# Last attention: turned scores two pairs later, augmented queries in a bank of their own, keys and values of all batches made in the last top-k quarter

## What was changed

In the last attention the turned scores lag four pairs (two steps pass without turned scores when it begins, and the program has two more steps at its end); `weighted` and the tails follow. ScalarE copies an augmented query behind the exponential of the step, and gathers a tail's output ahead of it. The augmented queries go to bank 6 instead of bank 5, which the tails use. Keys and values of the last attention for all four batches are made in the steps from 52 on, three steps a batch, in buffers for four batches; before, batch 0 had its turn in steps 53 to 57 and each other batch 16 steps later. The context's statistics go to the start of VectorE's list, the queries of batches 1 to 3 to bank 7 (which the MLP uses), and the queries' buffer is that of the top-k attention.

```diff
-        kl_m = early[:, 0:4096].rearrange("p (i j n) -> p i j n", i=2, j=JJ)
-        ql_z = early[:, 4096:6144].rearrange("p (i j n) -> p i j n", i=2, j=JJ)
+        kl_m = early[:, 0:8192].rearrange("p (i j n) -> p i j n", i=B, j=JJ)
+        ql_z = qc_z
+        NBUF = {"c": 2, "l": B}
...
-        STEPS = 2 * NPAIR + 8
+        STEPS = 2 * NPAIR + 10
+        def turned_pair(u):
+            p = u - 2 if u < NPAIR + 2 else u - 4
+            return p if 0 <= p < 2 * NPAIR and (p < NPAIR) == (u < NPAIR + 2) else None
+        def weighted_quad(u):
+            if u % 2 == 0:
+                return None
+            i = (u - 5) // 2 if u < NPAIR + 5 else (u - 7) // 2
+            return i if 0 <= i < NPAIR and (i < NPAIR // 2) == (u < NPAIR + 5) else None
+        def tail(u, at):
+            tau, k = divmod(u - at - 12, 8)
+            if k == 0 and 0 <= tau < NT:
+                return tau
+            tau, k = divmod(u - at - 14, 8)
+            return tau if k == 0 and NT <= tau < 2 * NT else None
+        def aug_bank(i):
+            return bank[5][:, 0:P] if i < NPAIR // 2 else bank[6][:, 0:P]
+        def last_bank(b):
+            return bank[6] if b == 0 else bank[7]
+        K_AT = 3 * PER_B + 4
...
# ScalarE, in each step u
-                if u % 2 == 0 and 2 <= u <= 2 * NPAIR:
+                if u % 2 == 0 and 2 <= u <= NPAIR:
                     q_augmented(u // 2 - 1)
...
-                if 3 <= u < 2 * NPAIR + 3:
-                    exp_pair(u - 3)
-                if u % 8 == 4 and u > 8:
-                    o_gathered(u // 8 - 1)
-                    o_evicted(u // 8 - 1)
+                if tail(u, 0) is not None and u > NPAIR + 4:
+                    o_gathered(tail(u, 0))
+                if u >= 1 and turned_pair(u - 1) is not None:
+                    exp_pair(turned_pair(u - 1))
+                if u % 2 == 0 and NPAIR + 2 <= u <= 2 * NPAIR:
+                    q_augmented(u // 2 - 1)
+                if tail(u, 0) is not None:
+                    if u <= NPAIR + 4:
+                        o_gathered(tail(u, 0))
+                    o_evicted(tail(u, 0))
+                if b < B and k == 1:
+                    rstd_ctx(b)
...
-                    if k == 5:
-                        ctx_T_out("l", b - 3)
-                    if k == 7:
-                        keys_out("l", b - 3)
-                    if k == 9:
-                        values_out("l", b - 3)
+                if K_AT <= u < K_AT + 3 * B:
+                    c, stage = divmod(u - K_AT, 3)
+                    if stage == 0:
+                        ctx_T_out("l", c)
+                    if stage == 1:
+                        keys_out("l", c)
+                    if stage == 2:
+                        values_out("l", c)
# VectorE
+            dve.wait_ge(ctx_in, 16)
+            for b in range(B):
+                stats_ctx(b)
             for r in range(RG):
                 soft_self(0, r)
...
# TensorE, augment(i)
-                if u % 8 == 5 and u > 8:
+                if u < NPAIR and u % 8 == 5 and u > 8:
                     pe.wait_ge(o_out, u // 8)
-                if u % 8 == 7 and u > 8:
+                if u < NPAIR and u % 8 == 7 and u > 8:
                     pe.wait_ge(x_new, u // 8)
+                if i == NPAIR // 2:
+                    pe.wait_ge(kv["l"]["v_set"], B)
+                mm(aug_bank(i), top[:, jj, :], ident[:], start=True, stop=False)
+                mm(aug_bank(i), ident[:], q, start=False, stop=True).then_inc(aug_mm, 1)
# TensorE, scores_both(u)
-                turned = 0 <= u - 2 < 2 * NPAIR
+                p = turned_pair(u)
...
-                if turned:
-                    marks(u - 2)
+                if p is not None:
+                    marks(p)
```

More of the change, by code:

```diff
@@ L143, in pixart_kernel @@
         qc_z = sb("qc_z", [P, 2, JJ, L])
-        v_ctx = {s: sb(f"v_{s}", [P, 2, KC, H, DV]) for s in ("c", "l")}
+        ql_z = qc_z
+        NBUF = {"c": 2, "l": B}
+        v_ctx = {s: sb(f"v_{s}", [P, NBUF[s], KC, H, DV]) for s in ("c", "l")}
         top_c = sb("top_c", [P, JJ, P])
@@ L300, in _ @@
             g.memset(v_ctx["c"][:], 1.0).then_inc(consts_set, 1)
-            g.memset(v_ctx["l"][:], 1.0).then_inc(consts_set, 1)
             pool.wait_ge(ident_set, 2)
@@ L349, in _ @@
             normed("A", 1)
+            g.memset(v_ctx["l"][:], 1.0).then_inc(consts_set, 1)
             def gated(b):
@@ L372, in _ @@
                 b, k = divmod(u, PER_B)
-                if u % 8 == 4 and u > 8:
-                    o_normed(u // 8 - 1)
+                if tail(u, 0) is not None:
+                    o_normed(tail(u, 0))
                 if b == 0:
@@ L402, in _ @@
                         based(b - 2, 3)
[L403 to L407, removed]
+                if 3 <= b <= 6 and k == 1:
+                    normed("D", b - 3)
+                for c in range(B):
+                    if u == K_AT + 3 * c - 2:
+                        normed_ctx(c)
         @block.scalar
@@ L471, in q_last @@
                 for jj in range(JJ):
-                    s_.activation(ql_z[:, b % 2, jj, :], bank[6][:, L:2 * L], ACT.Identity, scale=zq[:, jj:jj + 1],
+                    s_.activation(ql_z[:, b % 2, jj, :], last_bank(b)[:, L:2 * L], ACT.Identity, scale=zq[:, jj:jj + 1],
                                   bias=b_ql[:, jj:jj + 1]).then_inc(ql_set, 1)
@@ L486, in keys_out @@
                 for jj in range(JJ):
-                    s_.activation((kc_m if s == "c" else kl_m)[:, b % 2, jj, :], kv_bank(s), ACT.Identity,
+                    s_.activation((kc_m if s == "c" else kl_m)[:, b % NBUF[s], jj, :], kv_bank(s), ACT.Identity,
                                   scale=mask4[:, jj:jj + 1],
@@ L492, in values_out @@
                 act.wait_ge(kv[s]["v_mm"], b + 1)
-                s_.activation(v_ctx[s][:, b % 2, :, :, 0:D], kv_bank(s).rearrange("p (c h d) -> p c h d", c=KC, h=H),
+                if s == "l" and b == 0:
+                    act.wait_ge(consts_set, 10)
+                s_.activation(v_ctx[s][:, b % NBUF[s], :, :, 0:D], kv_bank(s).rearrange("p (c h d) -> p c h d", c=KC, h=H),
                               ACT.Copy).then_inc(kv[s]["v_set"], 1)
@@ L539, in q_augmented @@
                 act.wait_ge(aug_mm, i + 1)
-                s_.activation(q_aug[:, i % 2, :], bank[5][:, 0:P], ACT.Copy).then_inc(aug_set, 1)
+                s_.activation(q_aug[:, i % 2, :], aug_bank(i), ACT.Copy).then_inc(aug_set, 1)
             def exp_pair(u):
@@ L580, in _ @@
                     turned_self(b + 1, k - 4)
-                if 3 <= u < 2 * NPAIR + 3:
-                    exp_pair(u - 3)
-                if u % 8 == 4 and u > 8:
-                    o_gathered(u // 8 - 1)
-                    o_evicted(u // 8 - 1)
-                if u % 8 == 6 and u > 8:
-                    o_turned(u // 8 - 1)
+                if tail(u, 0) is not None and u > NPAIR + 4:
[4 more added lines that the diff above has]
+                    q_augmented(u // 2 - 1)
+                if tail(u, 0) is not None:
+                    if u <= NPAIR + 4:
+                        o_gathered(tail(u, 0))
+                    o_evicted(tail(u, 0))
+                if tail(u, 2) is not None:
+                    o_turned(tail(u, 2))
+                if b < B and k == 1:
+                    rstd_ctx(b)
                 if b == 0 and k < 3:
@@ L622, in _ @@
                         rstd("D", b - 3)
[L623 to L626, removed]
+                    if k == (2 if b == 3 else 5):
+                        modulated("D", b - 3, last_bank(b - 3)[:, 0:L])
+                    if k == (3 if b == 3 else 6):
                         q_last(b - 3)
-                    if k == 5:
-                        ctx_T_out("l", b - 3)
-                    if k == 7:
-                        keys_out("l", b - 3)
-                    if k == 9:
-                        values_out("l", b - 3)
+                if K_AT <= u < K_AT + 3 * B:
[6 more added lines that the diff above has]
+                        values_out("l", c)
         @block.vector
@@ L791, in _ @@
                     maxima(u)
-                if u % 8 == 4 and u > 8:
-                    o_reciprocal(u // 8 - 1)
-                if u % 8 == 7 and u > 8:
-                    added(u // 8 - 1)
+                if tail(u, 0) is not None:
+                    o_reciprocal(tail(u, 0))
+                if tail(u, 3) is not None:
+                    added(tail(u, 3))
                 if b < B - 1:
@@ L819, in _ @@
                         stats("D", b - 3)
-                    if k == 1:
-                        stats_ctx(b - 3)
         @block.tensor
@@ L984, in operands @@
                     return qc_z[:, b % 2, jj, qt * P:(qt + 1) * P], kc_m[:, b % 2, jj, :]
-                return ql_z[:, b % 2, jj, qt * P:(qt + 1) * P], kl_m[:, b % 2, jj, :]
+                return ql_z[:, b % 2, jj, qt * P:(qt + 1) * P], kl_m[:, b, jj, :]
             def ready(u):
```

(72 more changed lines are left out.)

## The program it belongs to

```python
# first block, per batch
x = x + self_attn(ln(x)...) * g_msa
scores = einsum('bqhd,bkhd->bhqk', q, k) / sqrt(8)
top_s, top_i = top_k(scores, 16)                 # the top-k attention
attn = softmax(top_s)
x = x + (einsum(attn, gathered v) @ w_co + b_co) * g_mca
x = x + swiglu(ln(x)...) * g_mlp
# second block: the last attention
xq = ada_ln(x, t, Wss_q); xkv = ada_ln(context, t, Wss_kv)
q = xq @ Wq + bq; k, v = split(xkv @ Wkv + bkv)
attn = softmax(einsum('bqhd,bkhd->bhqk', q, k) / sqrt(8))
x = x + (einsum(attn, v) @ Wp + bp)
```

## Baseline

| | |
|---|---|
| time, median of 3 | 686.43 us (684.44 to 688.09) |
| profiled execution, its time | 689.86 us |
| profiled execution, its span | 688.1 us |
| granted TensorE clock, mean | 0.851 |
| TensorE busy | 537.6 us, 78% |
| VectorE busy | 466.9 us, 68% |
| ScalarE busy | 279.6 us, 41% |
| GpSimd busy | 87.8 us, 13% |

### Its profile

How to read it: one execution, slowest core, us unless ns; L and a number is a source line. 1 busy time by engine, 2 the same in 40 slices (tenths; PEclk the granted TensorE clock), 3 DMA queues, 4 the chain that set the end, 5 groups by cost and what they waited for, 6 DMA issues and landing times.

```text
span 688.1 us, 15427 instructions
## 1 busy us (share of the span) xinstructions
PE 537.6 (78%) x6557; PEld 395.4 (57%) x6557; DVE 466.9 (68%) x1123; ACT 279.6 (41%) x511; POOL 87.8 (13%) x137
## 2 busy tenths in 40 slices
PE   2768779768888887887968788888778688777775
PEld 2443456545565655565647566566666576565664
DVE  1426999899799899799898999633453343334440
ACT  1354253323353443343532433345654535534332
POOL 7023400200003000011021010031130002000000
PEclk9855899798699798798886889888998988889995
DMA  8000000000000000000000000000000000000000
GB/s 234 1 0 1 1 1 2 1 1 2 1 1 2 1 1 2 1 2 1 1 1 2 2 1 2 1 2 1 2 5 3 4 6 1 6 1 6 6 5 5
DMA packets 5022, 5.51 MB, mean 8 GB/s; under 512 B 502, under 2 KB 4124, under 8 KB 4956
## 3 DMA queue, kind: packets, MB, share of 16 engines
q1 hardware_dynamic: 4392, 3.42, 1.8%
q0 software_dynamic: 240, 0.85, 0.4%
q10 hardware_dynamic: 324, 0.27, 0.1%
HBM read 4.02 MB, written 0.52 MB: 7 GB/s over the span
## 4 chain that ended last, share of the span: by engine, by line
DVE 35%; PE 28%; issue 25%; ACT 8%; POOL 2%; DMA 1%; SPq 0%; POOLq 0%; DVEq 0%; ACTq 0%
DVE s L748 9%; DVE top_c L744 8%; DVE top L751 7%; DVE s L754 7%; PE wide L1004 5%; PE bank L1079 3%; PE wide L1044 3%; ACT pT L544 3%; PE bank L1090 2%; PE wide L1035 2%; PE wide L1031 1%; PE bank L883 1%; DMA x<-in_x 1%; PE bank L1018 1%; PE bank L1126 1%
## 5 line engine op out<-in xcount | busy, mean ns | idle before, releaser
L544 ACT ACTIVATE pT<-wide 128x1024 f32<-128x1024 f32 x128 | 130.8, 1022 | 115.5 <-PE wide L1044 115.5
L761 DVE TENSOR_REDUCE top_l<-wide 128x1 f32<-128x512 f32 x128 | 82.5, 686 | 112.4 <-PE wide L1004 112.3
L1004 PE MATMUL wide<-kc_m,qc_z 32*128 32x512 f32 x256 | 101.5, 764 | 13.0 <-DVE s L748 10.8
L1004 PE MATMUL wide<-early 32*128 32x512 f32 x256 | 86.3, 734 | 25.0 <-ACT pT L544 25.0
L744 DVE MAX8 top_c<-wide 128x8 f32<-128x512 f32 x128 | 82.6, 689 | 27.6 <-PE wide L1004 27.3
L1044 PE MATMUL wide<-q_aug,kc_m 32*128 32x128 f32 x1024 | 90.2, 322 | 0.0
L748 DVE MATCH_REPLACE8 s<-top_c,wide 128x512 f32<-128x512 f32 x128 | 86.4, 685 | 0.0
L1044 PE MATMUL wide<-q_aug,early 32*128 32x128 f32 x1024 | 85.4, 312 | 1.3 <-ACT pT L544 1.3
L754 DVE MATCH_REPLACE8 s<-top,s 128x512 bf16<-128x512 f32 x128 | 85.9, 682 | 0.0
L751 DVE MAX8 top<-s 128x8 f32<-128x512 f32 x128 | 82.0, 685 | 0.0
L1044 PEld LDWEIGHTS wide<-q_aug,kc_m 32*128 32x128 f32 x1024 | 75.6, 217 | 0.0
(11 more groups left out here) (192 smaller groups left out, 736.7 us busy)
## 6 DMA issues: line engine op xcount, KB each, us to landing
w_cond<-in_L_xcond_w_ada POOLq DMA_DIRECT2D x1, 576.0 KB, 5.5
w_m<-in_L_xcond_w_m SPq DMA_DIRECT2D x1, 512.0 KB, 4.9
x<-in_x SPq DMA_DIRECT2D x1, 256.0 KB, 5.6
w_m<-in_L_xcond_w_m SPq DMA_DIRECT2D x1, 256.0 KB, 5.3
out<-x SPq DMA_DIRECT2D x4, 64.0 KB, 1.6
x<-in_x SPq DMA_DIRECT2D x1, 192.0 KB, 6.5
w_qkv<-in_L_xcond_w_qkv ACTq DMA_DIRECT2D x1, 192.0 KB, 6.4
out<-x SPq DMA_DIRECT2D x4, 48.0 KB, 1.5
```

Of the source, the lines that this page charges most:

```text
L544: s_.activation(pT[:, (u // 2) % 2, u % 2, :], wide[1][:], ACT.Exp, scale=SCALE).then_inc(expd, 1)
L761: v.tensor_reduce(top_l[:, jj, at:at + 1], bank[j], AX_X, ALU.max).then_inc(mx, 1)
L1004: mm(bank[j], q[rows], k[rows], start=True, stop=True).then_inc(sc_mm, 1)
```

## Forecast, written ahead of the run

The prediction took the last attention to be bound by TensorE and ScalarE waiting on each other for each pair. Terms -21 - 12 - 4 + 3 + 6 = -28 us, three quarters taken, about -21: 665 us, between 649 and 680.

## Measured

Change in run time: -7.8%.

| | before | after |
|---|---|---|
| time, median of 4 runs each | 685.43 us (680.63 to 688.09) | 632.10 us (629.63 to 632.87) |
| ratio, 95% interval | | 0.9223 (0.9164 to 0.9282) |
| span of the profiled execution | 688.1 us | 627.9 us |
| granted TensorE clock, mean | 0.851 | 0.886 |
| TensorE busy | 537.6 us, 78% | 510.5 us, 81% |

A forecast was written before the change was run, and what follows sets the result against it.

The forecast's parts named there:

- The loop: Last attention: turned scores to end of exponential, 1.87 and 1.21 us, should both take about 1.21: 21 us less.
- the price of its start: Start of the last attention: the two steps without turned scores should cost about 3 us.
- the gather was put at 4 us: Tails of the last attention: gathering ahead of the exponential should take 4 us of TensorE's 15.1 us wait.
- Keys and values: Three of four makings leave the last attention: estimated 4 us a batch, 12 us less.
- The loss in the last top-k quarter: Last top-k quarter, VectorE the bound, TensorE already busy: three more batches should stall the top-k by some 6 us.
- The deduction of a quarter: Last attention, TensorE taken as over 80% busy: other work exposed, so three quarters of -28 us, about -21 us.

## Review

### Why the gain was twice the forecast

The main cause of the gain is that TensorE waits less for ScalarE in the last attention, by the longer lag with the copy behind the exponential and by the gather ahead of it, and so keeps the clock that it used to lose behind these waits. From the first exponential there to the last, TensorE was idle for 47.0 us and busy for 178.7 in the trace before, at a mean granted clock of 0.89; in the changed kernel idle for 21.6 and busy for 146.0, at 0.97. (Part of the busy time is work on keys and values that the change moved ahead; with that work left there the trace has 20.3 idle and 148.8 busy, at 1.00.) With the lag and the two orders but without the move of the keys and values the kernel took 630.36 us, the whole change 631.57, the kernel before 677.42 and 677.26 beside them.

- **The loop was right, the price of its start was not.** For each pair of heads TensorE writes turned scores, ScalarE exponentiates them, and only then TensorE can write the next. The forecast named this loop and took 0.66 us off each of 32 quads (two pairs), 21 us. The quiet periods, from exponential to exponential, went from 3.12 and 2.43 us to 2.44 and 2.43, 0.68 a quad. With lag and copy put back alone the kernel took 646.01 us, 14.4 more than with them; the forecast had 21 less 3 for the two steps without turned scores, 18. In the traces of these two the last attention differs by 22.8 us from first exponential to last, but with the longer lag its first exponential comes 10.74 us behind the last of the top-k attention, with the shorter 2.43: the start took 8.3 us longer, where 3 were forecast.
- **The step that failed: the gather was put at 4 us.** At a tail, which finishes the output of 128 queries, ScalarE gathers that output and TensorE then transposes it. By gathering ahead of the exponential the forecast took off "some of the 15.1 us that TensorE waits for it", 4 us; 13.1 of them went (the wait is 2.0 us now). With the gather alone put back behind the exponential, the kernel took 647.63 us: 16.1 more than the whole change. Of these, 8.7 are the wait itself (10.7 us against 2.0); the rest is not in that row, and the clock of the two middle quarters of the last attention (0.96 against 1.00) shows where part of it went.
- **What was overlooked: a wait here was paid again in the clock.** Before, after 1.77 us without work at a tail, TensorE's granted clock fell from 1.00 to 0.50 and stayed there for six microseconds of full work; the third quarter of the last attention (16 of its 64 pairs) had a mean of 0.85. Twelve unused matmuls in such waits made the kernel before faster, 667.86 us against 677.42 (ratio 0.9842, 0.9750 to 0.9933), with a mean clock of 1.00 in that quarter, and took 2.8 us from that tail's two periods (5.58 and 4.24 to 3.93 and 3.11 us). Of the causes that were named only the clock explains less time with more work. The forecast took waits at their face value. The Trainium skill ("TensorE: Matmul & The Clock Gate", section "What's actually happening") tells that the array runs at 1.2 GHz unless activity releases it to 2.4. The rows agree: 0.50 and 1.00 are these two levels, the lower one behind a wait, the higher one where TensorE was kept busy.
- **Keys and values: 12 us were right alone and nothing on top.** Moved alone they brought 12 us (665.36 against 677.42; 6 to 19 by the interval), as forecast for the last attention. But the forecast added terms that overlap: with the lag and the gather in place, a batch of keys costs 1.9 us where it stood, and the changed kernel lost most of that again in the clock (0.93 in the last quarter, where the kernel without the move has 1.00). Taken out one at a time, lag with copy, gather and move are worth 14, 16 and 0 us; the whole is 46 beside the same kernels (53 in the first comparison). That the parts cover for one another is shown for the keys and values; for lag and gather it is likely, as with the lag put back, and the copy with it, the tails' wait was 8.5 us though the gather stayed ahead of the exponential.
- **The loss in the last top-k quarter, put at 6 us, did not come.** VectorE idled 1.63 of 25 us there, but the top-k attention took 369.7 us from its first to its last MAX8 (VectorE's search for the largest scores), against 374.7 before and 369.5 with the keys and values left in their places.
- **The deduction of a quarter, for other work that would be exposed, was not needed either.** Its reason was misread: TensorE was busy for 188.6 of the last 243 us before, 78% and not over 80%, and in part at a clock of 0.50. The other work fits into the time of the exponential: two whole quarters of the last attention run at 40.5 us for 16 pairs, 2.53 a pair, little above the 2.44 of the loop alone.

Why TensorE waits for a gather behind the exponential is ScalarE's order: in the kernel before, copy, exponential and gather start at 606.89, 607.07 and 607.97 us, each about when the one ahead of it ends, and TensorE's transposes start at 608.63. The Trainium skill ("TensorE: Matmul & The Clock Gate", section "Architectural detail: the array is 16× 32×32, not 1× 128×128") states that ScalarE takes its instructions strictly first in, first out. These three starts agree.

What stays open: whether the clock falls at a given tail. With the keys and values alone moved, the third quarter ran at 1.00 and the last at 0.86 with two tails of the same work in each (3.93 us at a tail here, 5.66 there). That may be why the kernel before took from 674.35 us (at a mean clock of 0.870) to 690.05 (at 0.851), and the changed one 628.12 (at 0.890) to 633.71 (at 0.882); no run tested it. So the clock's share in the 46 us is shown at tails, and not added up. The own bank for the augmented queries was not tried by itself.

### What to carry to other kernels

Where one engine hands work to another in every step, put the hand-over that the other engine stands still for first in the list, and give what is made just in time a step or two of lead: here a change of order was worth 16 us and the lead, with the copy's place, 14. Read the granted clock in the stretch behind a wait before pricing that wait; count what a lead costs at the start; and do not add the prices of cures whose waits overlap.

### What the runs showed of the hardware

A wait of TensorE of 1.77 us was followed by a clock of 0.50 through some six microseconds in which it was busy all the time, so that the wait cost more afterwards (2.8 us in two steps) than by itself (1.5). Not every such wait did this: with the keys and values alone moved, one quarter of the last attention ran at 1.00 and the next, with equal tails, at 0.86. More work made the kernel before faster: twelve matmuls that nothing reads, placed in such waits, about 10 us (ratio 0.9842, 0.9750 to 0.9933).
